# Eight-group gated networks of six local layers: where the third down product of a group stands, and how many buffers its input has

## The chip, the cores and the metric

The kernel runs on one core of a Trainium2 chip. The metric is the device time of one execution in microseconds (us). The engines are TensorE (PE in the rows; its weight loads are PEld), VectorE (DVE), ScalarE (ACT), GpSimd (POOL) and SyncE (SP), which issues the DMAs. Each works through its own queue in order and waits on semaphores.

## The reference

Two blocks with modulated layer norms. The first block's second half is a stack of six local layers on 4096 tokens of 128 features, each an attention in windows of 32 and then a gated network:

```
def ffn_layer(x, g, bln, W1, b1, W2, b2):
    mu = x.mean(-1, keepdims=True)
    var = ((x - mu) ** 2).mean(-1, keepdims=True)
    xn = (x - mu) / jnp.sqrt(var + 1e-05) * g + bln
    hg = xn @ W1 + b1
    a, gate = jnp.split(hg, 2, -1)
    return a * jax.nn.gelu(gate, approximate=False) @ W2 + b2
for i in range(DEPTH):                       # 6
    x = attn_layer(shift_tokens(x), Wqkv[i], q_scale[i], k_scale[i], Wo[i]) + x
    x = ffn_layer(shift_tokens(x), ln_g[i], ln_b[i], W1[i], b1[i], W2[i], b2[i]) + x
```

W1 is 128 x 682 (two halves of 341), W2 is 341 x 128. Only this gated network (`ffn_layer`) is touched.

## The kernel before

The residual stream lies transposed in `yT`, 128 features by 4096 tokens. A gated network works on eight groups of 512 tokens (`LayerGroup`, `u.at` 0 to 7). The 341 hidden features are cut into three chunks of 114, 114 and 113.

For a group u the work is, by the names in the code:

- `turn` (PE): four transposes of the loaded, shifted tokens `lw_fs`; VectorE takes their statistics, GpSimd the inverse deviation `gm_rstd` (`turn` there). `norm`: VectorE normalizes to `gm_xn`, PE transposes it back, ScalarE scales and shifts to `gm_xnT`.
- `split`: ScalarE writes the high half `gm_xhigh` of `gm_xnT`, after the last chunk of the group before has read the old one (`a_done`); then VectorE writes the low half `gm_xlow` and counts `xn_parts`.
- `chunk(u, j)` (PE): six matmuls of 512 columns, three for the gate and three for the other half, from `gm_xhigh` and `gm_xlow`. It waits for the banks of chunk j - 2 to be read; `multiply` waits for `xn_parts` ahead of chunk 0.
- `gelu(u, j)` (ACT) writes `gm_gl`; `gated(u, j)` (DVE) multiplies it by the other half into `gm_hid` and counts `act_done`.
- `down(u, j)` (PE): one product of `w2` and `gm_hid`, summed over j in the bank `wa_ta` (called Y); `close(u)` (DVE) adds it to `yT` and counts `y_out`.

The order on each engine is written by hand. `groups` calls `multiply` for groups 1 to 5 in a loop of the device, again for group 6, and for group 7 `closing`, which lays the first two projections of the next layer's attention in between; the sixth layer has `multiply` there instead. Group 0 is written out in `whole`, mixed with the attention's end. The normalization, turning and split of later groups are called inside `multiply` as `norm_next`, `turn_later` and `split_next`. The file's VectorE order in `multiply` is

```
norm_next()
gated(u, 0)
gated(u, 1)
turn_later()
gated(u, 2)
split_next()
...
close(u)
```

Of the kernel before, what the change touches and what calls it, by code (L numbers as in the profile page):

```python
# [15 lines left out]
GRP = 512  # L16
NGRP = TOK // GRP
# [10 lines left out]
GCH = 3  # L28
# [395 lines left out]
class LayerGroup(Group):  # L424
    def __init__(self, layer, at, loop=None):
        super().__init__(at, loop)
        self.layer, self.final = layer, isinstance(layer, int)

    def n(self, per, r, lag=0):
        return self.layer * (per * NGRP) + self.count(per, r, lag)  # L430

# [66 lines left out]
def local_layers(nc, g, w, lw):  # L498
# [5 lines left out]
    with ExitStack() as ctx:  # L504
# [7 lines left out]
        w1, w2, b1, vec = lw.w1, lw.w2, lw.b1, lw.vec  # L512
# [28 lines left out]
        xnT = gb("xnT", [128, GRP])  # L541
        gp = [gb(f"x{n}", [128, GRP], F32R) for n in ("high", "low")]
        gl = gb("gl", [128, 2, GRP])
        hid = gb("hid", [128, 2, GRP])
        PJ = [ps("pj0"), ps("pj1")]
        TA, TB = ps("ta"), ps("tb")
        SC, OB = ps("sc", 2), ps("ob", 2)
# [4 lines left out]
        with nc.Block() as block:  # L552
# [81 lines left out]
            def _(pe):  # L634
# [13 lines left out]
                def keys_queries(u):  # L648
                    if u.k == 0:
                        pe.wait_ge(s.split_done, u.sequence(4, u.lead, 2))  # L650
                    if u.k == 2:
                        pe.wait_ge(s.split_done, u.sequence(4, u.lead, 4))
                    if u.was(1):
                        pe.wait_ge(s.rot_done, u.count(2, 1, 2))
                    else:
                        pe.wait_ge(s.w_low, u.layer * WPARTS + (WPARTS * u.ahead + WPARTS))
                    project(u, PJ[1], 1)
                    if u.was(1):
                        pe.wait_ge(s.v_out, u.count(1, 1, 1))
                    project(u, PJ[0], 0)  # L660
# [124 lines left out]
                def chunk(u, j):  # L785
                    r = glu_rows(j)
                    wait_chunk(pe, s.gelu_done, u, GCH, max(j - 1, 0))
                    three_passes(nc, GT[j % 2][0:r, :], [x[:, GLU + j * GW:GLU + j * GW + r] for x in w1],
                                 [x[:, :] for x in gp]).then_inc(s.gate_done, 1)
                    wait_chunk(pe, s.act_done, u, GCH, max(j - 1, 0))  # L790
                    three_passes(nc, AT[j % 2][0:r, :], [x[:, j * GW:j * GW + r] for x in w1],
                                 [x[:, :] for x in gp]).then_inc(s.a_done, 1)

                def down(u, j):
                    r = glu_rows(j)
                    pe.wait_ge(s.act_done, u.n(GCH, j + 1))
                    if j == 0 and u.at > 0:
                        pe.wait_ge(s.y_out, u.n(1, 1))
                    last = nc.tensor.matmul(Y[:, :], w2[0:r, j, :], hid[0:r, j % 2, :],
                                            start=(j == 0), stop=(j == GCH - 1))  # L800
                    if j == GCH - 1:
                        last.then_inc(s.down_done, 1)

                def multiply(u, turn_later, norm_next, split_next):
                    pe.wait_ge(s.xn_parts, u.n(1, 1))
                    chunk(u, 0)
                    chunk(u, 1)
                    norm_next()
                    down(u, 0)
                    turn_later()  # L810
                    chunk(u, 2)
                    down(u, 1)
                    down(u, 2)

                def closing(u, one, two):
                    pe.wait_ge(s.xn_parts, u.n(1, 1))
                    chunk(u, 0)
                    keys_queries(one)
                    chunk(u, 1)
                    down(u, 0)  # L820
                    values(one)
                    chunk(u, 2)
                    keys_queries(two)
                    down(u, 1)
                    down(u, 2)
                    values(two)

                def whole(layer, final=False):
                    slot(Slot(layer, 2, 0))
                    pe.wait_ge(s.w_o, layer * 16 + 16)  # L830
                    front(Slot(layer, 3, 0))
                    with pe.Fori(0, NB - 1) as loop:
                        back(Slot(layer, 3, 0, loop))
                        for k in range(UPS - 1):
                            slot(Slot(layer, k, 1, loop))
                        front(Slot(layer, 3, 1, loop))
                    back(Slot(layer, 3, NB - 1))
                    first = LayerGroup(layer, 0)
                    turn(first)
                    slot(Slot(layer, 0, NB))  # L840
                    slot(Slot(layer, 1, NB))
                    norm(first)
                    turn(LayerGroup(layer, 1))
                    slot(Slot(layer, 2, NB))
                    pe.wait_ge(s.w1_low, layer + 1)
                    pe.wait_ge(s.xn_parts, first.n(1, 1))
                    chunk(first, 0)
                    slot(Slot(layer, 3, NB))
                    chunk(first, 1)
                    norm(LayerGroup(layer, 1))  # L850
                    slot(Slot(layer, 4, NB))
                    down(first, 0)
                    turn(LayerGroup(layer, 2))
                    chunk(first, 2)
                    down(first, 1)
                    down(first, 2)
                    groups(pe, layer, multiply, closing, turn, norm)

                slot(Slot(0, 0, 0))
                slot(Slot(0, 1, 0))  # L860
# [140 lines left out]
            def _(dve):  # L1001
# [136 lines left out]
                def gated(u, j):  # L1138
                    r = glu_rows(j)
                    dve.wait_ge(s.gelu_done, u.n(GCH, j + 1))  # L1140
                    dve.wait_ge(s.a_done, u.n(GCH, j + 1))
                    if j < 2:
                        wait_chunk(dve, s.down_done, u, 1, 0)
                    nc.vector.scalar_tensor_tensor(
                        out=hid[0:r, j % 2, :], in0=AT[j % 2][0:r, :], scalar=b1[0:r, 0, j:j + 1],
                        in1=gl[0:r, j % 2, :], op0=ALU.add, op1=ALU.mult).then_inc(s.act_done, 1)

                def close(u):
                    dve.wait_ge(s.down_done, u.n(1, 1))
                    nc.vector.scalar_tensor_tensor(out=yT[:, u.cols()], in0=Y[:, :], scalar=vec[:, 2:3],  # L1150
                                                   in1=yT[:, u.cols()], op0=ALU.add, op1=ALU.add).then_inc(s.y_out, 1)

                def multiply(u, turn_later, norm_next, split_next):
                    norm_next()
                    gated(u, 0)
                    gated(u, 1)
                    turn_later()
                    gated(u, 2)
                    split_next()
                    if u.at == NGRP - 2 and not u.final:  # L1160

                        dve.wait_ge(s.w_loaded, u.layer * 48 + 96)
                        make_tables(u.layer + 2)
                    close(u)

                def closing(u, one, two):
                    gated(u, 0)
                    rotate(one, 0)
                    rotate(one, 1)
                    gated(u, 1)  # L1170
                    sums(one)
                    clamp(one)
                    gated(u, 2)
                    rotate(two, 0)
                    close(u)
                    rotate(two, 1)
                    newton(two)
                    sums(two)
                    clamp(two)

                def whole(layer, final=False):
                    units(dve, layer, slot, NB - 2)
                    first, second = LayerGroup(layer, 0), LayerGroup(layer, 1)
                    slot(Slot(layer, 0, NB))
                    turn(first)
                    slot(Slot(layer, 1, NB), lambda: norm(first))
                    scale_shift(first)
                    split(first)
                    slot(Slot(layer, 2, NB))
                    turn(second)  # L1190
                    slot(Slot(layer, 3, NB))
                    norm(second)
                    slot(Slot(layer, 4, NB))
                    gated(first, 0)
                    gated(first, 1)
                    turn(LayerGroup(layer, 2))
                    gated(first, 2)
                    split(second)
                    close(first)
                    groups(dve, layer, multiply, closing, turn, norm, split)  # L1200

                slot(Slot(0, 0, 0))
                slot(Slot(0, 1, 0))
# [1387 lines left out]
```

## Time and profile before

| | us |
|---|---|
| median of 3 runs | 3862.86 |
| lowest, highest | 3859.14, 3867.37 |
| span of the profiled execution | 3862.6 |
| TensorE busy in it | 3675.0 (95%) |
| VectorE busy | 3134.3 (81%) |
| ScalarE busy | 2886.4 (75%) |
| GpSimd busy | 2453.8 (64%) |

The span runs from the first to the last instruction of one execution. Busy shares are means over stages that differ; the gated networks are six stretches of about 60 us. The mean granted TensorE clock is 0.976 of full speed.

### The profile page before, as it was taken

Reading aid. Unit: us, or ns where it says so; the run is one execution under the profiler, and the core shown is the slowest. Engines: PE = TensorE matmul, PEld = TensorE weight load, DVE = VectorE, ACT = ScalarE, POOL = GpSimd, SP = SyncE. Lnnn points to the kernel's source line nnn. Section 1 sums busy time; section 2 is a strip of 40 time slices with the busy share of each in tenths; the row PEclk is TensorE's granted clock in tenths of the full one; section 3 lists DMA queues with packets and bytes.
Section 4 is the critical chain, followed back from the end, with each engine's and each line's share of the span. In section 5 each row is a group of like instructions: output and inputs, shape, how many; then the busy total and the mean of one; then the engine's idle time right before and its main releaser. Section 6 shows DMA issues by size and latency. Waiting matters only on the chain. (4 is left out here: it accounts for less than half of the span.)

```text
span 3862.6 us, 189335 instructions
## 1 busy us (share of the span) xinstructions
PE 3675.0 (95%) x70910; PEld 2943.1 (76%) x70910; DVE 3134.3 (81%) x9407; ACT 2886.4 (75%) x8517; POOL 2453.8 (64%) x2556
## 2 busy tenths in 40 slices
PE   7869999999999999999999999999999999899997
PEld 4558888688886788876888868888688886466665
DVE  7878888688887788877888878888788887666667
ACT  5758888478885688866888758888478885677775
POOL 3657777377774677755777647777377773454553
PEclk8979999999999999999999999999999999899998
DMA  1013333233332233332333323333233331100000
GB/s 48 1 56 83 81 82 81 60 81 81 81 81 69 72 81 80 82 83 58 83 80 82 90 52 81 81 81 82 60 81 81 81 81 46 36 1 0 0 0 28
DMA packets 305289, 245.99 MB, mean 64 GB/s; under 512 B 74485, under 2 KB 299860, under 8 KB 304340
## 3 DMA queue, kind: packets, MB, share of 16 engines
q1 hardware_dynamic: 305108, 243.72, 25.0%
q8 instruction: 96, 1.57, 0.2%
q14 instruction: 85, 0.70, 0.1%
HBM read 24.54 MB, written 2.12 MB: 7 GB/s over the span
## 5 line engine op out<-in xcount | busy, mean ns | idle before, releaser
L1233 POOL TENSOR_TENSOR wa_t<-wa_t,wa_rn 128x512 f32<-128x512 f32 x768 | 785.4, 1043 | 280.5 <-DVE wa_rn L1061 277.0
L893 ACT ACTIVATE wa_pb<-wa_sc,wa_nm 128x64 f32<-128x64 f32 x3072 | 672.5, 330 | 365.1 <-DVE wa_nm L1083 340.1
L1239 POOL TENSOR_TENSOR wa_t<-wa_t 128x512 f32<-128x512 f32 x384 | 496.1, 1292 | 409.7 <-DVE wa_t L1037 409.6
L1035 DVE TENSOR_TENSOR wa_t<-wa_pj,wa_ctab 128x512 f32<-128x512 f32 x768 | 527.0, 686 | 210.5 <-PE wa_ta L637 137.6
L45 PE MATMUL wa_pj<-lw_wqkv_high,wa_xhigh 128*128 128x512 f32 x1152 | 532.7, 462 | 36.3 <-DVE wa_t L1037 17.7
L876 ACT ACTIVATE wa_sq<-wa_pj 128x512 f32<-128x512 f32 x768 | 487.5, 636 | 60.4 <-PE wa_pj L47 57.8
L1248 POOL TENSOR_TENSOR wa_t<-wa_t 128x512 f32<-128x512 f32 x384 | 490.1, 1276 | 0.0
L47 PE MATMUL wa_pj<-lw_wqkv_high,wa_xlow 128*128 128x512 f32 x1152 | 459.9, 399 | 0.0
L46 PE MATMUL wa_pj<-lw_wqkv_low,wa_xhigh 128*128 128x512 f32 x1152 | 457.6, 397 | 0.9 <-issue 0.9
L1043 DVE TENSOR_REDUCE wa_raw<-wa_sq 128x16 f32<-128x1024 f32 x384 | 448.9, 1169 | 0.0
L696 PE MATMUL wa_ob<-wa_oT,lw_wo 128*128 128x128 f32 x3120 | 419.7, 278 | 2.7 <-DVE wa_on L1095 2.6
L756 PE MATMUL wa_ob<-wa_vv,wa_pT 64*32 64x65 f32 x24576 | 388.5, 227 | 25.1 <-issue 22.5
L696 PEld LDWEIGHTS wa_ob<-wa_oT,lw_wo 128*128 128x128 f32 x3120 | 382.4, 193 | 7.0 <-issue 5.1
L756 PEld LDWEIGHTS wa_ob<-wa_vv,wa_pT 64*32 64x32 f32 x24576 | 317.7, 105 | 37.2 <-issue 28.3
L2215 POOL TENSOR_TENSOR mq_pb<-mq_pb,mq_rs 128x256 f32<-128x256 f32 (+1 forms) x256 | 206.2, 826 | 219.7 <-DVE mq_rs L2360 219.7
L743 PE MATMUL wa_sc<-wa_kT,wa_qT 64*32 64x64 f32 x24576 | 327.9, 223 | 1.9 <-issue 1.8
L1036 DVE TENSOR_TENSOR wa_t<-wa_pj,wa_stab 128x256 f32<-128x256 f32 x768 | 316.9, 413 | 0.0
L1037 DVE TENSOR_TENSOR wa_t<-wa_pj,wa_stab 128x256 f32<-128x256 f32 x768 | 316.8, 413 | 0.0
L743 PEld LDWEIGHTS wa_sc<-wa_kT,wa_qT 64*32 64x32 f32 x24576 | 300.3, 105 | 2.8 <-issue 2.4
L1083 DVE TENSOR_REDUCE wa_nm<-wa_sc 128x8 f32<-128x512 f32 x384 | 265.5, 691 | 44.8 <-PE wa_sc L743 22.0
L45 PEld LDWEIGHTS wa_pj<-lw_wqkv_high,wa_xhigh 128*128 128x128 f32 x1152 | 217.7, 189 | 107.5 <-DVE wa_t L1037 29.7
L1095 DVE TENSOR_TENSOR wa_on<-wa_ob,wa_rs 128x512 f32<-128x512 f32 x384 | 261.3, 681 | 1.5
(291 smaller groups left out, 8631.5 us busy)
## 6 DMA issues: line engine op xcount, KB each, us to landing
wa_vv<-wa_vt SPq DMA_DIRECT2D x2304, 65.0 KB
wa_vv<-wa_vt SPq DMA_DIRECT2D x1152, 32.5 KB
lw_wqkv<-L_ffn_Wqkv SPq DMA_DIRECT2D x6, 1536.0 KB, 6.2
lw_xs<-yT SPq DMA_DIRECT2D x96, 64.0 KB
lw_fs<-yT SPq DMA_DIRECT2D x48, 128.0 KB
lw_xs<-yT SPq DMA_DIRECT2D x96, 63.8 KB
lw_fs<-yT SPq DMA_DIRECT2D x96, 63.8 KB
lw_wo<-L_ffn_Wo SPq DMA_DIRECT2D x6, 512.0 KB, 4.1
```

The lines of the kernel that those rows point to most:

```text
L45: nc.tensor.matmul(out, lhs[0], rhs[0], start=start, stop=False)
L46: nc.tensor.matmul(out, lhs[0], rhs[1], start=False, stop=False)
L47: return nc.tensor.matmul(out, lhs[1], rhs[0], start=False, stop=stop)
L696: last = nc.tensor.matmul(OB[:, 0, Y0:Y0 + 128], wo[:, PR * h + j, :], oT[:, u.tile(5), PR * h + j, :], start=(j == 0), stop=(j == PR - 1) ...
L743: last = nc.tensor.matmul(SC[q, e, p * KEYS:(p + 1) * KEYS], qT[r, u.par(2), p, q], kT[r, h2, p, k0:k0 + KEYS], start=False, stop=True, sk ...
L756: last = nc.tensor.matmul(OB[q, e, p * VW:(p + 1) * VW], pT[r, u.par(3), p, q], vv[r, u.ring(3), n, p, :], start=True, stop=True, skip_gro ...
L876: nc.scalar.activation(sq[:, j * HG:(j + 1) * HG, :], PJ[j][:, :].rearrange("p (h d) -> p h d", h=HG), ACT.Square).then_inc(s.sq_done, 1)
L893: last = nc.scalar.activation(pb[:, u.par(2), p, e, :], SC[:, e, p * KEYS:(p + 1) * KEYS], ACT.Exp, bias=nm[:, u.par(2), e, p:p + 1])
L1035: nc.vector.tensor_tensor(t1[:, b, j], x, table(ctab, slice(0, HD)), ALU.mult)
L1233: nc.gpsimd.tensor_tensor(here, here, rn[:, u.par(1), j * HG:(j + 1) * HG].unsqueeze(2).broadcast_to((128, HG, HD)), ALU.mult).then_inc(s. ...
L1239: nc.gpsimd.tensor_tensor(t1[:, b, 0], t1[:, b, 0], t2[:, b, 0], ALU.add).then_inc(s.qadd_done, 1)
L1248: nc.gpsimd.tensor_tensor(t1[:, b, 1], t1[:, b, 1], t2[:, b, 1], ALU.add).then_inc(s.kadd_done, 1)
```

## The change

The third product `down(u, 2)` of a group is no longer issued at the end of its own group but behind the first chunk of the next one; `before()` names the group before. `close(u)` moves with it on VectorE. In the six layers' last group nothing moves, but in the sixth layer the last product and the last close are written behind `groups`. So that the third gated product can wait in memory, `gm_hid` has three places instead of two.

```
+    def before(self):
+        return LayerGroup(self.layer, self.at - 1, self.loop)
...
-        hid = gb("hid", [128, 2, GRP])
+        hid = gb("hid", [128, GCH, GRP])
...
-                    last = nc.tensor.matmul(Y[:, :], w2[0:r, j, :], hid[0:r, j % 2, :],
+                    last = nc.tensor.matmul(Y[:, :], w2[0:r, j, :], hid[0:r, j, :],
...
                 def multiply(u, turn_later, norm_next, split_next):
                     pe.wait_ge(s.xn_parts, u.n(1, 1))
                     chunk(u, 0)
+                    down(u.before(), 2)
                     chunk(u, 1)
                     norm_next()
                     down(u, 0)
                     turn_later()
                     chunk(u, 2)
                     down(u, 1)
-                    down(u, 2)
 
                 def closing(u, one, two):
                     pe.wait_ge(s.xn_parts, u.n(1, 1))
                     chunk(u, 0)
+                    down(u.before(), 2)
                     keys_queries(one)
                     chunk(u, 1)
                     down(u, 0)
...
                     down(first, 1)
-                    down(first, 2)
                     groups(pe, layer, multiply, closing, turn, norm)
+                    if final:
+                        down(LayerGroup(layer, NGRP - 1), 2)
...
-                        out=hid[0:r, j % 2, :], in0=AT[j % 2][0:r, :], scalar=b1[0:r, 0, j:j + 1],
+                        out=hid[0:r, j, :], in0=AT[j % 2][0:r, :], scalar=b1[0:r, 0, j:j + 1],
...
                 def multiply(u, turn_later, norm_next, split_next):
                     norm_next()
+                    close(u.before())
                     gated(u, 0)
                     gated(u, 1)
...
-                    close(u)
 
                 def closing(u, one, two):
+                    close(u.before())
                     gated(u, 0)
...
-                    close(first)
                     groups(dve, layer, multiply, closing, turn, norm, split)
+                    if final:
+                        close(LayerGroup(layer, NGRP - 1))
```

TensorE from the end of group 0 into the loop of `multiply`, before: L799 is `down`, L466 the wait for `xn_parts`, `wa_sc` and `wa_tb` the banks of the chunks, 114 and 113 rows their sizes.

```order
L799 MATMUL wa_ta<-gm_hid,lw_w 128x512
L796 REGISTER_ALU
L799 MATMUL wa_ta<-gm_hid,lw_w 128x512
L454 UNCONDITIONAL_BRANCH
L454 ISA
L466 ISA
L45 MATMUL wa_sc<-gm_xhigh,lw_w_high 114x512
L46 MATMUL wa_sc<-gm_xlow,lw_w_high 114x512
L47 MATMUL wa_sc<-gm_xhigh,lw_w_low 114x512
L45 MATMUL wa_sc<-gm_xhigh,lw_w_high 114x512
L46 MATMUL wa_sc<-gm_xlow,lw_w_high 114x512
L47 MATMUL wa_sc<-gm_xhigh,lw_w_low 114x512
```

The same place with the change, where `down` is L802 and the wait L469:

```order
L802 MATMUL wa_ta<-gm_hid,lw_w 128x512
L457 UNCONDITIONAL_BRANCH
L457 ISA
L469 ISA
L45 MATMUL wa_sc<-gm_xhigh,lw_w_high 114x512
L46 MATMUL wa_sc<-gm_xlow,lw_w_high 114x512
L47 MATMUL wa_sc<-gm_xhigh,lw_w_low 114x512
L45 MATMUL wa_sc<-gm_xhigh,lw_w_high 114x512
L46 MATMUL wa_sc<-gm_xlow,lw_w_high 114x512
L47 MATMUL wa_sc<-gm_xhigh,lw_w_low 114x512
L802 MATMUL wa_ta<-gm_hid,lw_w 128x512
L45 MATMUL wa_tb<-gm_xhigh,lw_w_high 114x512
```

One down product now stands ahead of the wait instead of two, and the other between the last matmul of chunk 0 and the first of chunk 1.

VectorE at the same place, before: L1135 is the low half of the input, L1150 `close`, L1121 the normalization of a later group, L1144 the gated product.

```order
L1135 TENSOR_TENSOR gm_xlow<-gm_xnT,gm_xhigh 128x512
L1150 SCALAR_TENSOR_TENSOR yT<-wa_ta,lw_vec,yT 128x512
L454 UNCONDITIONAL_BRANCH
L454 ISA
L1119 ISA
L1121 TENSOR_SCALAR gm_xn<-wa_pj,gm_mv,gm_rstd 128x128 x4
L1140 ISA
L466 ISA
L1144 SCALAR_TENSOR_TENSOR gm_hid<-wa_sc,lw_b,gm_gl 114x512
```

With the change, where these are L1140, L1155, L1126 and L1149:

```order
L1140 TENSOR_TENSOR gm_xlow<-gm_xnT,gm_xhigh 128x512
L457 UNCONDITIONAL_BRANCH
L457 ISA
L1124 ISA
L1126 TENSOR_SCALAR gm_xn<-wa_pj,gm_mv,gm_rstd 128x128 x4
L1154 ISA
L1155 ISA
L1155 SCALAR_TENSOR_TENSOR yT<-wa_ta,lw_vec,yT 128x512
L1145 ISA
L1149 SCALAR_TENSOR_TENSOR gm_hid<-wa_sc,lw_b,gm_gl 114x512
```

`close` of the group before has moved from ahead of the normalization to behind it, directly ahead of the first gated product.

## Rows read from the trace of the kernel before

**Rows 1.** The page's totals: busy us, share of the span, instructions, by engine

```profile
PE 3675.0 (95%) x70910; PEld 2943.1 (76%) x70910; DVE 3134.3 (81%) x9407; ACT 2886.4 (75%) x8517; POOL 2453.8 (64%) x2556
```

**Rows 2.** Windows, groups 1 to 7 of layer 1: length, busy us, PEclk, DMA

```profile
704.08:759.98 55.90, 55.59 (x224) 36.05 (x224) 42.30 (x117) 25.49 (x37) 23.99 (x28) 1.00 0.10 23
```

**Rows 3.** Timeline of PE, one loop round: start, us, instruction

```profile
720.45 0.40 PE L46 MATMUL wa_sc<-gm_xlow,lw_w_high 128*114 128x512 f32 x1
...
722.99 0.60 PE L782 MATMUL wa_pj<-ident,gm_xn 128*128 128x128 f32 x4
723.42 1.05 PE L799 MATMUL wa_ta<-gm_hid,lw_w 114*128 114x512 f32 x2
724.31 0.60 PE L772 MATMUL wa_pj<-ident,lw_fs 128*128 128x128 f32 x4
...
726.14 1.02 PE L799 MATMUL wa_ta<-gm_hid,lw_w 114*128 114x512 f32 x2
...
727.21 1.12 PE L799 MATMUL wa_ta<-gm_hid,lw_w 113*128 113x512 f32 x2
...
728.40 0.39 PE L46 MATMUL wa_sc<-gm_xlow,lw_w_high 128*114 128x512 f32 x1
```

**Rows 4.** Source view of `down`: duration ns min/median/max, first and last start; waits

```profile
L799 PE MATMUL wa_ta<-gm_hid,lw_w x288: 590/592/697, 699.5 to 3294.0; 114*128 114x512 f32 x96, 113*128 113x512 f32 x48
...
  DVE gm_hid L1144: 52.7, 60
```

**Rows 5.** Timeline of PEld: third down product, next chunk 0; at group 7

```profile
727.21 0.30 PEld L799 LDWEIGHTS wa_ta<-gm_hid,lw_w 113*128 113x128 f32 x2 [0.88 <-DVE gm_hid L1144]
...
727.93 0.17 PEld L45 LDWEIGHTS wa_sc<-gm_xhigh,lw_w_high 128*114 128x114 f32 x1 [0.43 <-issue]
...
750.60 0.30 PEld L799 LDWEIGHTS wa_ta<-gm_hid,lw_w 113*128 113x128 f32 x2 [0.88 <-DVE gm_hid L1144]
...
751.20 0.17 PEld L45 LDWEIGHTS wa_sc<-gm_xhigh,lw_w_high 128*114 128x114 f32 x1 [0.30 <-DVE gm_xlow L1135]
```

**Rows 6.** Timeline of DVE, the same round

```profile
720.56 0.75 DVE L1150 SCALAR_TENSOR_TENSOR yT<-wa_ta,lw_vec,yT 128x512 f32 x1 [0.76 <-PE wa_ta L799]
721.27 1.37 DVE L1121 TENSOR_SCALAR gm_xn<-wa_pj,gm_mv,gm_rstd 128x128 f32<-128x128 f32 x4
722.55 0.74 DVE L1144 SCALAR_TENSOR_TENSOR gm_hid<-wa_sc,lw_b,gm_gl 114x512 f32<-114x512 f32 x1
...
726.40 0.75 DVE L1144 SCALAR_TENSOR_TENSOR gm_hid<-wa_sc,lw_b,gm_gl 113x512 f32<-113x512 f32 x1
727.07 0.68 DVE L1135 TENSOR_TENSOR gm_xlow<-gm_xnT,gm_xhigh 128x512 fp32r<-128x512 f32 x1
728.50 0.75 DVE L1150 SCALAR_TENSOR_TENSOR yT<-wa_ta,lw_vec,yT 128x512 f32 x1 [0.75 <-PE wa_ta L799]
```

**Rows 7.** Timeline of ACT and POOL, the same round

```profile
726.39 0.63 ACT L952 ACTIVATE gm_xhigh<-gm_xnT 128x512 fp32r<-128x512 f32 x1
...
726.74 1.02 POOL L1278 TENSOR_TENSOR gm_rstd<-gm_rstd,mhalf 128x4 f32<-128x4 f32 x1
```

**Rows 8.** Timeline of DVE, low half of group 7's input

```profile
750.47 0.68 DVE L1135 TENSOR_TENSOR gm_xlow<-gm_xnT,gm_xhigh 128x512 fp32r<-128x512 f32 x1
```

**Rows 9.** Timeline of group 7: the next layer's rotation and value projection

```profile
755.18 0.69 DVE L1035 TENSOR_TENSOR wa_t<-wa_pj,wa_ctab 128x512 f32<-128x512 f32 x1 [1.21 <-ACT wa_sq L876]
...
756.58 0.19 PEld L45 LDWEIGHTS wa_pj<-lw_wqkv_high,wa_xhigh 128*128 128x128 f32 x1 [0.65 <-DVE wa_t L1037]
```

**Rows 10.** Two waits of PE in the timeline, and the windows behind them

```profile
699.48 0.70 PE L799 MATMUL wa_ta<-gm_hid,lw_w 114*128 114x512 f32 x1 [1.04 <-DVE gm_hid L1144]
...
766.39 0.49 PE L45 MATMUL wa_pj<-lw_wqkv_high,wa_xhigh 128*128 128x512 f32 x1 [2.94 <-issue]
...
699.00:704.00 5.00, 4.47 (x16) 2.43 (x16) 3.69 (x13) 1.32 (x2) 1.21 (x2) 1.00 0.57 157
...
766.70:768.80 2.10, 2.10 (x7) 1.49 (x6) 0.00 (x0) 0.00 (x0) 1.50 (x2) 0.52 0.33 78
```

More of the change, by code:

```diff
@@ L427, in __init__, with before @@
         self.layer, self.final = layer, isinstance(layer, int)
+    def before(self):
+        return LayerGroup(self.layer, self.at - 1, self.loop)
     def n(self, per, r, lag=0):
@@ L543, in local_layers @@
         gl = gb("gl", [128, 2, GRP])
-        hid = gb("hid", [128, 2, GRP])
+        hid = gb("hid", [128, GCH, GRP])
         PJ = [ps("pj0"), ps("pj1")]
@@ L798, in down @@
                         pe.wait_ge(s.y_out, u.n(1, 1))
-                    last = nc.tensor.matmul(Y[:, :], w2[0:r, j, :], hid[0:r, j % 2, :],
+                    last = nc.tensor.matmul(Y[:, :], w2[0:r, j, :], hid[0:r, j, :],
                                             start=(j == 0), stop=(j == GCH - 1))
@@ L806, in multiply @@
                     chunk(u, 0)
+                    down(u.before(), 2)
                     chunk(u, 1)
@@ L812, in multiply @@
                     down(u, 1)
-                    down(u, 2)
                 def closing(u, one, two):
@@ L817, in closing @@
                     chunk(u, 0)
+                    down(u.before(), 2)
                     keys_queries(one)
@@ L855, in whole @@
                     down(first, 1)
-                    down(first, 2)
                     groups(pe, layer, multiply, closing, turn, norm)
+                    if final:
+                        down(LayerGroup(layer, NGRP - 1), 2)
                 slot(Slot(0, 0, 0))
@@ L1144, in gated @@
                     nc.vector.scalar_tensor_tensor(
-                        out=hid[0:r, j % 2, :], in0=AT[j % 2][0:r, :], scalar=b1[0:r, 0, j:j + 1],
+                        out=hid[0:r, j, :], in0=AT[j % 2][0:r, :], scalar=b1[0:r, 0, j:j + 1],
                         in1=gl[0:r, j % 2, :], op0=ALU.add, op1=ALU.mult).then_inc(s.act_done, 1)
@@ L1154, in multiply @@
                     norm_next()
+                    close(u.before())
                     gated(u, 0)
@@ L1163, in multiply @@
                         make_tables(u.layer + 2)
-                    close(u)
                 def closing(u, one, two):
+                    close(u.before())
                     gated(u, 0)
@@ L1198, in whole @@
                     split(second)
-                    close(first)
                     groups(dve, layer, multiply, closing, turn, norm, split)
+                    if final:
+                        close(LayerGroup(layer, NGRP - 1))
                 slot(Slot(0, 0, 0))
```

## The prediction

> **What bounds the kernel now.** I read the page's totals first, then the stretch of one local layer's gated network, then single instructions of one round of its loop.
>
> The totals show TensorE busy for 95% of the span [rows 1]. In the 55.9 us from the first chunk of group 1 to the last gated product of group 7 it is busy for 55.59 us at the full granted clock [rows 2]. A record's end is modelled and overlaps the next, so that figure can hide gaps, and I go by starts. Matmuls of a chunk start 0.23 us apart; a down product is two instructions of 0.43 us, 0.86 us together (from 723.45 to the next transposes at 724.31) [rows 3]; there are 144 of them in six layers, each recorded twice [rows 4]. One round of the loop: the first matmul of chunk 0 really begins one spacing ahead of the second, at 720.45 - 0.23 = 720.22, although its record starts earlier. Chunks 0 and 1 last 12 x 0.23 = 2.77 (to 722.99), four transposes 0.44-0.46, down(0) 0.86 (to 724.31), four transposes 0.44, chunk 2 1.38 (to about 726.14). Then down(1) from 726.14 to 727.00. Then TensorE waits for the third gated product, which VectorE ends at 726.40 + 0.75 = 727.15; the weights load at 727.21. The next chunk 0 begins at 728.40 - 0.23 = 728.17, a period of 7.95 us, so down(2) runs from 728.17 - 0.86 = 727.31, 0.10 after its load [rows 3, 5, 6]. Lost in a round: 0.31 us before down(2), almost nothing elsewhere. The wait that the profile lists there totals 52.7 us in 60 waits [rows 4], but most of each lies under the running down(1).
>
> The second thing to see is what chunk 0 itself waits for. It needs the low half of the next group's input. ScalarE can write the high half only after chunk 2 has read the old one: 726.39 to 727.02 [rows 7]. VectorE is then in the third gated product until 727.15 and writes the low half at 727.07 + 0.68 = 727.75 [rows 6]. Chunk 0's weights load at 727.93 [rows 5], 0.18 later. At the boundary from group 6 to 7 the same end is 750.47 + 0.68 = 751.15 [rows 8], the load is at 751.20, and the profile names this low half as what the load waited for [rows 5]. So **down(1) and down(2) together fill a gap that exists for another reason**: chunk 2's end to the next input, 726.14 to about 728.03 (load plus 0.10). They fill 1.72 of 1.89 us. Neither the ScalarE copy nor VectorE's order around it is touched by the change.
>
> **The change, part by part.**
>
> Down(2) leaves the gap. TensorE is free at 727.00 but chunk 0 still cannot begin before 727.93 + 0.10 = 728.03, against 728.17 now: won, 0.14 us. At the boundary to group 7 the wait gets a register instruction ahead of it, like those of the loop: 751.15 + 0.18 + 0.10 = 751.43 against 750.60 + 0.96 = 751.56 now, won 0.13 [rows 5, 8]. I take 0.13 for all. What follows the end of chunk 2 is otherwise as before, so TensorE now idles from 727.00 to 728.03.
>
> Down(2) arrives between chunk 0 and chunk 1. There TensorE has no idle time: chunk 0, chunk 1, transposes and down(0) follow each other without a gap. So it costs its full 0.86 us, and everything up to the next end of chunk 2 moves by as much. Its data have been ready for over a microsecond; that wait is gone, but it was worth only 0.31 us, and the input wait behind it takes it over. Net for one boundary: 0.86 - 0.13 = 0.73. There are seven per layer (0 to 1 up to 6 to 7). 7 x 0.73 = 5.11 us.
>
> VectorE: close(u-1), 0.75 us, moves from behind the split to behind the normalization, ahead of the gated products of u. It has to wait for the moved product. From the load of down(2) to close is 728.50 - 727.21 = 1.29 now [rows 5, 6]. With T the start of chunk 0, the load comes at T + 1.38 - 0.10 = T + 1.28, close at T + 2.57, the first gated product 0.70 later (close to the next instruction is 720.56 to 721.27 now) at T + 3.27, done T + 4.01, down(0) can run at T + 4.17 (0.06 to the load, 0.10 more). TensorE arrives at T + 1.38 + 0.86 + 1.38 + 0.44 = T + 4.06. **A new stall of about 0.11 us** before down(0). Now this margin is just even: product done 722.55 + 0.74 = 723.29, down(0) runs from 723.45 [rows 3, 6]. Behind close on VectorE are both gated products; the second (T + 3.96 to 4.71) is needed only by down(1). The normalization gets earlier: nothing stands ahead of it but the inverse deviation, ready at 726.74 + 1.02 = 727.76 [rows 7], so it lasts about T - 0.2 to T + 1.2 and TensorE's transposes do not wait. I count the stall in the five groups of the loop, 0.55 us per layer; in the sixth and seventh, whose close waits by itself or which has other work ahead of down(0), at zero. From both sides: below, zero if close starts as soon as the product's last column is out; above, 0.25 in all six if its start slips by another 0.15, the step between the loop's 0.18 and the 0.05 us of a direct wait [rows 5, 6, 8].
>
> Third place for the gated product: removes the reuse of the first buffer, so no write waits; no instruction is added, 512 more columns of memory. Nothing. Down_done waits stay ahead of the gated products 0 and 1, and close has already waited for the same count. No DMA is moved: the loads of the next groups hang on the transposes, those of the next layer's sequences on the closing of group 0, which is long past when they are asked for.
>
> Group 7 of a layer that is not the last: ScalarE's squares and VectorE's rotation follow the projection that chunk 0 and now down(2) stand ahead of. VectorE sits idle 1.21 us before that rotation [rows 9], and close plus a gated product take T + 2.57 to T + 4.01, while the squares (T + 0.73 later than now, 755.9 in this layer's times; T is 751.4) come later still: no extra cost, and no saving, since TensorE's load of the value projection is freed by that same rotation [rows 9]. All of it shifts, 0.73 us. The two last down products stay where they are.
>
> Sum: 6 x (5.11 + 0.55) = 34.0 us. Against its own execution, 3862.6 + 34.0 = 3896.6; the median of the runs shown lies 0.3 us above that span, so 3896.9.
>
> **Rivals.**
>
> 1. Lesser price (0.15). Part of the 0.18 us between low half and load is the loop's branch, which now is over before the wait ends; then chunk 0 loads 0.05 after the low half, as at group 7 [rows 5, 8], and 0.13 more is won per boundary; with no stall of down(0): 42 x 0.60 = 25 us, 3888.
>
> 2. Faster (0.04), the other side: chunk 0 is not held by the low half, the 0.18 us being only issue time behind down(2), and starts right behind down(1). Then the 0.31 us stall goes away 42 times: -13 us, 3850. It decides only if the low half comes by about 726.9, 0.9 us sooner than the row says; break even needs the new idle time to stay under 0.3 us. Against it: VectorE's order ahead of the split is unchanged, and at group 7 the trace names it as the releaser.
>
> 3. Absorbed (0.03): the shift ends at slack at the layer's end, where TensorE waits 2.94 us [rows 10] for something not named. If that wait had a fixed end, only the last layer would pay, 5.7 us, 3868.6, within 0.2%. Against it: what precedes it are the last rotation and the loop's branch, and both shift.
>
> 4. Clock (0.06). After 2.94 us idle, the stretch from 766.7 to 768.8 is granted 0.52, i.e. the 1.2 GHz level, at a loss of about 1.0 us; after 1.04 us idle (699.48) the stretch 699 to 704 keeps 1.00, the 2.4 GHz level [rows 10]. The new idle time is 1.03 us in each of 42 boundaries. If each brought such a slow stretch: 42 us more, 3939. By rows it should not. The Trainium skill (TensorE: Matmul & The Clock Gate, section HAM oscillation) tells of a kernel whose brief, frequent idle times between groups of matmuls made the clock swing between its levels; by that rule this rival happens, by the trace at 699.48 it does not, and regular recurrence is what no row here shows.
>
> 5. Deeper VectorE stall (0.12): close is later than worked out and down(0) waits 0.25 us in six groups: 6 x (5.11 + 1.5) = 40 us, 3902.
>
> **How the numbers follow.** The forecast (34 us, give or take 4) has 0.60. The range 3887 to 3904 takes in rivals 1 and 5 and leaves out 2, 3 and 4 and a part for what I did not think of. 0.2% is 7.7 us, about what a measurement of this kernel can tell from no change. Slower by more: 0.93 (forecast, 1, 4, 5); within: 0.03; faster: 0.04.
>
> **What would show it.** Right: in a loop round, down(2)'s two instructions between the chunk-0 and chunk-1 matmuls, no wait for the gated product on them; TensorE's load for chunk 0 waiting 0.9 us or more, idle, for the low half; period 8.75 to 8.8 us instead of 7.95; down(0)'s load released by the gated product with some 0.1 us lost; the granted clock still 1.00. Wrong: the low half landing earlier relative to the end of chunk 2 than 1.6 us, a period below 8, or a round granted less than the full clock.

## The result and the profile after

The changed kernel takes 3896.74 us (median of 4 runs, 3891.0 to 3900.69) against 3864.08 us for the kernel before (median of 4, 3859.14 to 3867.37): a ratio of 1.0085, 95% interval 1.0069 to 1.0102, so 32.7 us more. The profiled execution spans 3892.2 us, 29.6 more than that of before. The forecast was 3897 us, from 34.0 us more.

The page of the changed kernel, its totals, beside [rows 1]:

```profile
PE 3673.1 (94%) x70910; PEld 2940.9 (76%) x70910; DVE 3136.8 (81%) x9407; ACT 2883.1 (74%) x8517; POOL 2453.3 (63%) x2556
```

Every engine does the same number of instructions for the same busy time within 4 us. Nothing was added; the span grew by waiting.

One round of the loop over groups 1 to 5, TensorE's timeline (start, us, instruction, idle time before it and its releaser), beside [rows 3]. L802 is `down`:

```profile
712.21 1.02 PE L802 MATMUL wa_ta<-gm_hid,lw_w 114*128 114x512 f32 x2
714.02 0.48 PE L45 MATMUL wa_sc<-gm_xhigh,lw_w_high 128*114 128x512 f32 x1 [0.79 <-DVE gm_xlow L1140]
714.34 0.40 PE L46 MATMUL wa_sc<-gm_xlow,lw_w_high 128*114 128x512 f32 x1
...
715.49 1.02 PE L802 MATMUL wa_ta<-gm_hid,lw_w 113*128 113x512 f32 x2
```

Down(1) starts at 712.21 and occupies TensorE until 713.07. Then it does nothing until chunk 0's first matmul at 714.34 - 0.23 = 714.11. That is 1.04 us idle (the row says 0.79, as it lets down(1) end later), ended by the low half of the input. Then chunk 0, and down(2) at 715.49 without a wait.

The weight loads of the same kernel: chunk 0 of one round, the third product and down(0) behind it, chunk 0 of the next, beside [rows 5]:

```profile
714.01 0.17 PEld L45 LDWEIGHTS wa_sc<-gm_xhigh,lw_w_high 128*114 128x114 f32 x1 [1.61 <-issue]
...
715.26 0.42 PEld L802 LDWEIGHTS wa_ta<-gm_hid,lw_w 113*128 113x128 f32 x2
...
718.13 0.30 PEld L802 LDWEIGHTS wa_ta<-gm_hid,lw_w 114*128 114x128 f32 x2
...
722.73 0.17 PEld L45 LDWEIGHTS wa_sc<-gm_xhigh,lw_w_high 128*114 128x114 f32 x1 [1.61 <-issue]
```

The third product no longer waits for its gated product (before, its load stood idle for 0.88 us, of which 0.31 us held up TensorE), and chunk 0's load has 1.61 us of idle time ahead of it instead of 0.43. ("Issue" in such a row means that the profile shows nothing that the load waited for; the matmul's own row above names the low half.) The round is 722.73 - 714.01 = 8.72 us instead of 7.95.

VectorE in the same round, beside [rows 6]; L1149 gated product, L1140 low half, L1126 normalization, L1155 close:

```profile
713.15 0.68 DVE L1140 TENSOR_TENSOR gm_xlow<-gm_xnT,gm_xhigh 128x512 fp32r<-128x512 f32 x1
713.99 1.37 DVE L1126 TENSOR_SCALAR gm_xn<-wa_pj,gm_mv,gm_rstd 128x128 f32<-128x128 f32 x4 [0.17 <-POOL gm_rstd L1285]
716.66 0.75 DVE L1155 SCALAR_TENSOR_TENSOR yT<-wa_ta,lw_vec,yT 128x512 f32 x1 [1.31 <-PE wa_ta L802]
717.33 0.74 DVE L1149 SCALAR_TENSOR_TENSOR gm_hid<-wa_sc,lw_b,gm_gl 114x512 f32<-114x512 f32 x1
```

The low half ends at 713.83, 1.62 us after chunk 2 (712.21); before it was 727.75 - 726.14 = 1.61. The input comes as late after chunk 2 as it did, and one product stands in this gap instead of two. The first gated product now ends at 718.07 and down(0)'s load comes at 718.13, so down(0) runs from 718.23. TensorE was through with the work ahead of it at about 718.17, so 0.06 us are lost here.

The window of this round, beside [rows 2] (length, busy of PE, PEld, DVE, ACT, POOL, then the granted clock):

```profile
714.01:722.73 8.72, 7.93 (x32) 5.05 (x33) 6.04 (x19) 3.47 (x5) 3.50 (x5) 1.00 0.13 30
```

The clock stays at its upper level, and the mean granted clock of the whole execution is 0.979 (0.976 before). Over the six layers the stretch from the first to the last down product, by the starts of their loads, grew from 366.0 to 397.8 us: 61.5 to 66.7 in each of the first five layers, 58.3 to 64.3 in the sixth. That is 31.8 us, 2.2 more than the spans differ by. The five intervals between the stretches add up to 2228.0 us before and 2224.2 us now; they vary by some microseconds from run to run, without the change too.

The waits, in total over the kernel (us, times, longest), show the exchange; in the kernel before the first row had 28.1 us and `PEld wa_ta` 46.4 us in 54 waits, the wait of chunk 0's matmul for the low half was absent, and that of chunk 0's load for it came to 2.1 us in 7 waits:

```profile
DVE yT L1155 <- PE wa_ta L802: 60.9, 43, 2.6
...
PE wa_sc L45 <- DVE gm_xlow L1140: 31.9, 42, 0.8
...
PEld wa_ta L802 <- DVE gm_hid L1149: 10.6, 15, 1.2
```

The 42 waits for the low half are the 6 x 7 boundaries.

### The profile page after: what moved, and what is told of

It reads as the page before. It is cut to its first block and busy times, and to the rows that moved or that the text cites. A ratio compares the mean times of both kernels' runs of the same rounds, so it can differ in the third digit from the quotient of the medians.

```text
span 3892.2 us, 189295 instructions
## 1 busy us (share of the span) xinstructions
PE 3673.1 (94%) x70910; PEld 2940.9 (76%) x70910; DVE 3136.8 (81%) x9407; ACT 2883.1 (74%) x8517; POOL 2453.3 (63%) x2556
## 5 line engine op out<-in xcount | busy, mean ns | idle before, releaser
L881 ACT ACTIVATE wa_sq<-wa_pj 128x512 f32<-128x512 f32 x768 | 487.7, 637 | 64.3 <-PE wa_pj L47 62.5
```

Source lines behind the costliest of these rows:

```text
L881: nc.scalar.activation(sq[:, j * HG:(j + 1) * HG, :], PJ[j][:, :].rearrange("p (h d) -> p h d", h=HG), ACT.Square).then_inc(s.sq_done, 1)
```

## The experiments

All but the first row were timed beside the kernel before, 5 or 11 times each. "Round" is the distance of chunk 0's loads in the loop of the first layer, "stretches" the six distances from first to last down product added up (with all three in the gap, the first one stands later in group 0, so that row's sum is shorter for this reason too).

| kernel | median, us | before, us | ratio (95%) | round, us | stretches, us |
|---|---|---|---|---|---|
| changed kernel | 3896.74 | 3864.08 | 1.0085 (1.0069 to 1.0102) | 8.72 | 397.8 |
| both late | 3930.81 | 3861.22 | 1.0181 (1.0168 to 1.0195) | 9.58 | 433.7 |
| close moved alone | 3859.57 | 3861.22 | 0.9997 (0.9988 to 1.0006) | 7.95 | 366.2 |
| close second | 3891.35 | 3861.22 | 1.0076 (1.0062 to 1.009) | 8.67 | 395.3 |
| all three in the gap | 3841.64 | 3861.22 | 0.9946 (0.9932 to 0.9959) | 7.61 | 342.4 |
| loop written out | 3858.66 | 3861.47 | 0.9989 (0.998 to 0.9998) | 7.95 | 366.2 |
| changed, written out | 3891.89 | 3861.47 | 1.0073 (1.0059 to 1.0087) | 8.61 | 393.6 |
| early input | 3862.80 | 3861.47 | 1.0005 (0.9996 to 1.0014) | 7.95 | 371.0 |
| changed, early input | 3855.11 | 3861.47 | 0.9980 (0.9971 to 0.9989) | 7.64 | 359.4 |

**Both late: one more product out of the gap.** On the changed kernel:

```
                     chunk(u, 0)
+                    down(u.before(), 1)
                     down(u.before(), 2)
...
                     chunk(u, 2)
-                    down(u, 1)
```

The same in `closing`, in `whole` behind group 0, and once more at the end of the sixth layer.

> The changed kernel with the second down product moved behind the next group's first chunk as well, so that the gap between chunk 2 and the next input holds no product at all. If a down product taken out of that gap costs its full 0.86 us because the input wait keeps the gap as long as it was, each boundary costs another 0.86 us: 42 x 0.86 = 36 us beyond the changed kernel, about 3929 us, +1.7% against before, and a loop round of about 9.55 us; the wait for the low half of the input grows to about 1.9 us. If the cost of the change came from VectorE's close standing ahead of the gated products, the second product adds only what it delays close, under 0.3 us per group, and the time is under 3912 us. If idle time of 1.9 us in every round brings the clock to its lower level, the granted clock of the stretch falls below 1.00 and the time is over 3940 us.

Measured: 3930.81 us, 34 us beyond the changed kernel by medians, 36.9 us if each is taken against the kernel before that was timed beside it, and 35.9 us by the stretches. The round is 9.58 us, 0.86 longer than 8.72, which is one product. Each of the two products taken out of the gap cost its full length or nearly so, and this cost is not VectorE's: close starts later here, too (idle 2.19 us ahead of it), but the gated products behind it follow at once. VectorE's timeline of this kernel (L1156 close, L1150 gated product):

```profile
718.94 0.75 DVE L1156 SCALAR_TENSOR_TENSOR yT<-wa_ta,lw_vec,yT 128x512 f32 x1 [2.19 <-PE wa_ta L802]
719.61 0.74 DVE L1150 SCALAR_TENSOR_TENSOR gm_hid<-wa_sc,lw_b,gm_gl 114x512 f32<-114x512 f32 x1
```

The clock is not it either: TensorE idles for 1.9 us in every round, and the window of one round is still granted 1.00. The mean over the whole execution is 0.980.

```profile
705.82:715.40 9.58, 7.93 (x32) 5.05 (x33) 5.96 (x19) 3.47 (x5) 1.41 (x3) 1.00 0.12 28
```

**Close moved alone.** TensorE's part taken from before, VectorE's from the changed kernel, with three places. On the changed kernel:

```
                     chunk(u, 0)
-                    down(u.before(), 2)
                     chunk(u, 1)
...
                     down(u, 1)
+                    down(u, 2)
```

In `closing` the moved product goes too, `whole` has that of group 0 back behind down(1), and the one behind `groups` in the sixth layer goes.

> TensorE's order of before (third product at the end of its group), VectorE's order of the changed kernel (close behind the normalization of the next group) and three places for the gated product. If the loss is TensorE's alone: no change against before within 0.1%, round 7.95 us. If the moved close is what costs: slower, up to the 33 us of the changed kernel. The third place for the gated product is in it, so that its cost is bounded too.

Measured: 0.9997 (0.9988 to 1.0006), round 7.95 us, stretches 366.2 against 366.0 us. The place of close on VectorE and the third buffer together cost nothing that can be measured while the product itself stays where it was.

**Close second.** On the changed kernel:

```
                     norm_next()
-                    close(u.before())
                     gated(u, 0)
+                    close(u.before())
                     gated(u, 1)
...
-                    if j < 2:
-                        wait_chunk(dve, s.down_done, u, 1, 0)
```

These are two edits in one: the order, and a wait dropped.

> The changed kernel, with close behind the first gated product instead of ahead of it, and without the wait that held that gated product until the product before it was done (three places make it needless). The stall before down(0), 0.06 us in the trace of the changed kernel, goes: 30 loop rounds x 0.06 and a few tenths in the last layer, 2 us below the changed kernel, about 3895 us, +0.8% against before. If VectorE's order were a large part of the loss, it would come out at 3885 us or less.

Measured: 3891.35 us, ratio 1.0076; its interval overlaps that of the changed kernel, so the times alone don't settle it. The traces do: the round is 8.67 instead of 8.72 us, the stretches of the first five layers 66.5 instead of 66.7, and that of the sixth 62.9 instead of 64.3. The stall before down(0) was real: about 0.05 us a round in the first five layers and larger in the sixth. Of the 31.8 us of the stretches, 2.5 go with VectorE's order and its wait, and 29.3 stay with the moved product.

**All three in the gap: the opposite move.** On the kernel before, with the three places:

```
                     norm_next()
-                    down(u, 0)
                     turn_later()
                     chunk(u, 2)
+                    down(u, 0)
                     down(u, 1)
                     down(u, 2)
```

The same for group 0 in `whole`; `closing` is left as it was.

> The opposite move: the kernel before with three places, and the first down product moved behind chunk 2, so that all three stand in the gap ahead of the next input. If the gap of 1.89 us is set by the input and TensorE's work elsewhere is gapless, then 3 x 0.86 = 2.58 us overfill it, the wait of 0.31 us for the third gated product is hidden behind two products instead of one, and a round takes 3 x 1.38 + 0.88 + 2.58 = 7.60 us instead of 7.95: with seven groups a layer that end so, 0.33 us each, and about 1 us in group 0, where down(0) waits for its gated product now, 6 x 3.2 = 19 us faster than before, about 3845 us, -0.5%. If TensorE's order around the gap did not matter and the wait were only hidden time, no change.

Measured: 3841.64 us, 0.9946, 20 us faster than before. The round is 7.61 us, against 7.60 worked out. The timeline of this kernel, VectorE's low half (L1135) and TensorE's next load:

```profile
708.52 0.68 DVE L1135 TENSOR_TENSOR gm_xlow<-gm_xnT,gm_xhigh 128x512 fp32r<-128x512 f32 x1
```

```profile
708.88 0.19 PEld L799 LDWEIGHTS wa_ta<-gm_hid,lw_w 113*128 113x128 f32 x1 [0.24 <-DVE gm_hid L1144]
...
709.74 0.18 PEld L45 LDWEIGHTS wa_sc<-gm_xhigh,lw_w_high 128*114 128x114 f32 x1 [0.24 <-issue]
```

The low half is done at 709.20, half a microsecond before TensorE comes to chunk 0; the wait for the gated product is down from 0.88 to 0.24 us, which two products in front of it cover. Now TensorE waits for nothing in the round: 7.61 us is what its work adds up to. This is the fastest of all kernels here.

**The input taken away as a cause.** The strongest test of the theory is to let the moved product stand and remove what holds chunk 0. The input halves get two buffers by the parity of the group; ScalarE writes the high half ahead of the third gelu, GpSimd the low half. Two buffers in a loop of five rounds need the loop written out, hence two controls.

```
-    with eng.Fori(0, NGRP - 3) as loop:
-        multiply(LayerGroup(layer, 1, loop), ...)
+    for n in range(1, NGRP - 2):
+        multiply(LayerGroup(layer, n), ...)
...
-        gp = [gb(f"x{n}", [128, GRP], F32R) for n in ("high", "low")]
+        gp = [gb(f"x{n}", [128, 2, GRP], F32R) for n in ("high", "low")]
...
                     norm_next()                       # ACT
+                    split_next()
                     gelu(u, 2)
-                    split_next()
...
+                    split_next()                      # POOL, gone from DVE
                     turn_later()
```

> Control: the kernel before, with the loop over groups 1 to 5 written out (two input buffers need it). Either theory: within 0.2% of before, 3861 us; a gain of at most 0.13 us at six boundaries, if part of the 0.18 us between low half and load is the loop's own.

> Control: the changed kernel with the same loop written out. As the changed kernel, 30 to 33 us above before, less the up to 0.13 us per boundary by which the low half may be seen sooner without the loop (5 us in all): 3888 to 3894 us.

> The order of before, written out, with two buffers for the split input, its high half written by ScalarE ahead of the third gelu and its low half by GpSimd, so that both are ready before chunk 2 ends. My theory: TensorE's work is as before and down(2) still waits for the third gated product; chunk 0 then follows at once, as it nearly does before. Round 7.9 us, within 0.2% of its control. A theory by which the input wait costs before too would have it faster by more than 10 us.

> The order of the changed kernel, written out, with the same early input. This tells the cause apart: if chunk 0's wait for the low half is what makes the moved product cost its 0.86 us, that wait is gone here, chunk 0 starts right behind down(1), the 0.31 us wait for the gated product goes too and the round is 7.66 to 7.72 us: 8 to 13 us faster than before (3848 to 3853) and some 40 us faster than its control. If the cost lay in the moved product or close as such, it stays within 10 us of its control, near 3890.

Measured: the written-out loop alone does next to nothing (0.9989, round 7.95). The changed kernel written out is at 1.0073 with a round of 8.61, 0.11 less than in the loop. Two things make up this difference. Chunk 0's load comes 0.12 us after the low half (711.80) instead of 0.18:

```profile
711.92 0.17 PEld L45 LDWEIGHTS wa_sc<-gm_xhigh,lw_w_high 128*114 128x114 f32 x1 [1.55 <-issue]
```

And VectorE's close starts 0.09 us sooner after chunk 0's first matmul (714.48 - 712.02 = 2.46 us instead of 716.66 - 714.11 = 2.55), so the stall before down(0), about 0.05 us, is gone.

The early input alone: 1.0005, round 7.95, as the gated product still holds down(2). Early input and moved product together: 3855.11 us, 36.8 us below its control, round 7.64 us instead of 8.61. TensorE there, where down(1) and the next chunk 0 touch (start to start 712.86 - 0.23 - 711.76 = 0.87):

```profile
711.76 1.02 PE L802 MATMUL wa_ta<-gm_hid,lw_w 114*128 114x512 f32 x2
712.22 0.80 PE L45 MATMUL wa_sc<-gm_xhigh,lw_w_high 128*114 128x512 f32 x1
712.86 0.39 PE L46 MATMUL wa_sc<-gm_xlow,lw_w_high 128*114 128x512 f32 x1
```

So the same moved product that costs 33 us with the late input saves time with the early one: 7.7 us against the same early input without the move (3862.80), 6.4 us against the kernel before. This 6.4 (by the interval 4 to 11) is below the 8 to 13 expected. What I had missed is on GpSimd: the low half takes it 1.29 us a group, its splitting of the next layer's weights comes later, and the first projection of the next layer then waits. In the kernel with early input alone:

```profile
752.82 1.36 POOL L1267 TENSOR_TENSOR lw_wqkv_low<-lw_wqkv,lw_wqkv_high 128x512 fp32r<-128x512 f32 x1
...
754.62 0.52 POOL L1216 TENSOR_TENSOR wa_xlow<-lw_xs,wa_xhigh 128x128 fp32r<-128x128 f32 x1
755.27 0.50 PE L45 MATMUL wa_pj<-lw_wqkv_high,wa_xhigh 128*128 128x512 f32 x1 [0.65 <-POOL wa_xlow L1216]
```

By starts TensorE idles for about 0.9 us ahead of this projection, where it has no idle time in the written-out kernel before. That is most of the difference between its stretches, 371.0 us, and 366.2, which is about 1 us in each of five layers. With early input and moved product the same wait is listed, at 0.85 us.

## Why the prediction was right, point by point

**Down(2) leaves the gap, won 0.13 us.** Confirmed in the loop: chunk 0 ran at 714.11, 1.90 us after the end of chunk 2 at 712.21, against 2.03 before (726.14 to 728.17). The low half's time after chunk 2 did not move (1.62 and 1.61), and taking the low half's wait away turned the loss into a gain. At the boundaries to groups 6 and 7 of the first layer the load came 0.12 and 0.13 us after the low half, where the prediction had put 0.18.

**Down(2) costs its full 0.86 us between the chunks.** Confirmed, and once more by the second product moved: 8.72 to 9.58. Net of what was won, the 42 boundaries cost 29.3 us (the stretches of close second) against 6 x 5.11 = 30.7 forecast. The round itself, 8.72 us, lies just under the 8.75 to 8.8 named as the sign of being right.

**The stall before down(0), 0.11 us in five groups, none in the last two.** The mechanism was right, the sizes were off both ways. In the first five layers it takes about 0.05 us of a round, half of what I put in, and the stretch grew by 5.2 us and not 5.66. The sixth layer, which stands outside the loop over layers, had more than its share, 6.0. In a round of its loop over groups close starts 2.69 us after chunk 0's first matmul (3274.72 - 3272.03) instead of 2.55, and down(0) is held for 0.17 us instead of 0.06. With close second these rounds are 0.15 to 0.17 us shorter, and the first one 0.38, which is 1.0 of the 1.4 us that this layer wins. Why close starts later there stays open. The other 0.4 us are in the last group: it has no projections between chunk 0 and down(0) and no normalization, and the load of down(0) waits, where I had counted nothing for group 7; in the changed kernel's weight loads:

```profile
3319.14 0.30 PEld L802 LDWEIGHTS wa_ta<-gm_hid,lw_w 114*128 114x128 f32 x2 [0.56 <-DVE gm_hid L1149]
```

Over six layers the sum is 31.8 against 34.0. That the measured median, 3896.74, meets the forecast of 3896.9 is luck: it compares a median with a sum on another base, the medians differ by 32.7 and the profiled spans by 29.6, and the interval of the ratio is 27 to 39 us.

**Close and the third buffer free by themselves.** Confirmed by the close moved alone.

**The rivals.** 1, the lesser price: no. In the loop the load still comes 0.18 us after the low half; written out it is 0.12, so 0.06 us a round go with the loop, not 0.13, and the change leaves the loop in place. 2, chunk 0 not held by the input: ruled out. 3, absorbed at the layer's end: no, all layers paid. 4, the clock: the window of a round is granted 1.00 with 1.04 us idle in each round and also with 1.9 us idle in each, and the mean over the whole execution is 0.979 and 0.980. The Trainium skill (TensorE: Matmul & The Clock Gate, section A second HAM failure mode: psum-queue depth-cycling, just behind the one that the prediction names) tells of a kernel whose clock swings because TensorE idles briefly and often between its groups of matmuls. At the lengths and the rhythm measured here this does not happen. 5, a deeper stall of VectorE: no in the first five layers (0.06 us a round); in the loop of the sixth it was 0.17 us, over the 0.11 of the forecast and under the 0.25 of this rival.

## What to carry to other kernels

A wait in front of an instruction is only worth moving work for if nothing else holds the instruction behind it. Measure from the event that opens the gap to the latest of everything that must come before its end; work inside the gap is free up to that length, unless it waits for something itself, and work moved out of it costs its full duration if the engine is busy elsewhere. Here the gap was 1.89 us long and held 1.72 us of work. A round of this kernel is TensorE's own work, 3 x 1.38 + 0.88 + 3 x 0.86 = 7.60 us, plus what it idles: about 0.3 us before the change, 1.04 + 0.06 with it, 1.9 with both products late, nothing with all three in the gap. So the gap wanted more work in it, not less: moving a third product in gained 20 us, as it also covered the wait for the gated product, where moving one out lost 33.

## What the runs showed of the hardware that I had not expected

How soon chunk 0's load follows the low half of its input depends on where in the program it stands. In the loop over groups inside the loop over layers it came 0.18 to 0.19 us after the low half's end, before and after the change. In the changed kernel it came after 0.12 to 0.13 us where only one of the two loops is around it (groups 6 and 7 of the first layer, the loop of the sixth), and after 0.05 us where none is (groups 6 and 7 of the sixth layer). Written out, the changed kernel has 0.12 to 0.13 at all seven boundaries of the first layer. The number of loops alone does not give it, though: the kernel before has 0.05 us at group 7 of the first layer [rows 5, 8], and 0.05 to 0.06 at all seven boundaries when written out. Which instruction takes the difference is not shown. In the changed kernel the step from 0.18 to 0.12 is 0.06 us of every round; in the kernel before it is hidden behind down(2), as its round stays at 7.95 when written out.

GpSimd took 1.29 us for the low half of 128 x 512 that VectorE makes in 0.68.
